# A pipelined vision block on one core: steps moved between ticks, and one fixed bank for the scores

## The chip, the cores and the metric

The kernel runs on one core of a Trainium2 chip. The metric is the device time of one execution in microseconds (us). Five engines work side by side, each on its own instruction stream: PE (matrix multiplications; the profile shows its weight loads apart as PEld), ACT (functions such as exp and relu), DVE (vector operations), POOL (elementwise work) and SP (issues the DMA transfers). They meet only at semaphores: an instruction that waits holds up everything behind it on its own engine.

## What is computed

For each of 8 images (128 channels, 32 x 32 = 1024 pixels), shortened:

```python
x = x + conv_block(ln_c(x))                  # ln_c: over the channels
t = tokens(x)                                # 1024 tokens of 128 channels
x = image(t + peer_ffn(ln_t(t)))

def conv_block(x):
    t = cbs(x, cv1)                          # 1x1 conv, norm, silu
    ys = [t[:, :64], t[:, 64:]]
    for l in range(2):                       # two attention layers
        z = cbs(ys[-1], m_cv1[l])            # 3x3 conv, norm, silu
        q, k, v = qkv(z)                     # 4 heads of 16
        a = softmax(q @ (k + r) / 4)         # 1024 x 1024 for each head
        z = silu(norm(m_cv2[l] @ (a @ v)))
        ys.append(ys[-1] + z)
    return cbs(concat(ys), cv2)              # 1x1 conv, norm, silu

def peer_ffn(x):                             # 8 heads, 64 keys on each of two sides
    sx, sy = top16(keys_x @ q), top16(keys_y @ q)
    s = top16(of all sums sx + sy)           # picks 16 of 16384 experts
    return softmax(s) * gelu(x @ down[picked]) @ up[picked]
```

## The kernel before

The program is one software pipeline, fixed when it is built. Time is cut into *ticks* g. Image i starts 64 ticks after image i - 1 (T_IMG), and each of its steps has a fixed offset o = g - 64 i. An image is in work for some 300 ticks, so four or five images overlap, and the pattern of steps repeats every 64 ticks; *phase* means the tick modulo 64. Each engine is written as a loop over the ticks that issues the steps of that tick in a fixed order, so the order on an engine is set by the tables of offsets and, within a tick, by the order of the loops. Semaphore waits hold the engines together.

**Attention** (layer 0 from offset 0, layer 1 from offset 96; 32 ticks of scores each, and 20 ticks later 32 ticks of shifted scores). In the first part each tick handles one *pair* (128 queries of one head). PE multiplies the queries by the differences of the two halves of the keys (L1206, tile Kd) and then by the first half of the keys (L1212, tile Ks). ACT takes the relu of the first product (L749, tile above). DVE adds the second product and takes the row maximum (L1023, tile mx). In the second part each tick has two shifted matmuls (L1235), whose products ACT exponentiates (two L741, tile P); every second tick PE multiplies by the values (L1246). In most ticks both parts run, for two different attentions. PE's order in a tick is: the pair's two matmuls, the two shifted ones (an *even* and an *odd* one), L1246, then the other steps.

**PSUM banks** for that: the difference product has bank DIF. The score product alternates between the two banks TURN with the pair's number; the even shifted product takes the TURN bank that the scores leave free in that tick, and the odd one has bank SECOND. In a tick the score matmul (L1212) thus waits for the row maximum of the pair before the last one and for the exponential of the last tick's even shifted product; the even shifted matmul waits for the row maxima of all pairs of earlier ticks, and the odd one for the odd exponential before it.

**Chain**: per layer, a 3x3 convolution in six ticks t (t = 0 to 2 conv_rest, L1290; t = 3 to 5 conv_pairs, L1292). Each handles two halves of the image (part 0 and 1), which write different partitions (0 to 63 and 64 to 127) of bank CH. In tick t = 0 a bias matmul (L1288) opens the sum of each half. Then come the query and key products, which POOL, ACT and SP split into three bf16 parts and carry to the layout of the scores; the differences of the keys (tile Fd) are split likewise: POOL L584, L618, L625, and ACT L780, L784. Layer 0's convolution starts at offset -28, layer 1's at 61; the last query and key products (QK_END) are at -20 and 69. At the end of an attention POOL copies the reciprocals of the sums (L591, tile recs), for which PE waits in L1263, and adds the residual (Y, L559), for which the next convolution waits (L1288).

**Close** (cv2), for each half: three matmuls, cv2_a, cv2_b and cv2_c (L1313 to L1315), then tanh on ACT (L801) and two steps on DVE (L1068, L1072), a mean and a variance.

**FFN**: eight tiles of 128 tokens, eight ticks each. Counted from the tile's own start: sims at -4 and -2 (PE L1176, fp32), their copies at -3 and -1 (ACT L702), top-8 and replacements on DVE, the candidates at 4 (POOL L511 and L520, tiles shf and cand), their top-16 (DVE L963, L972, L979, L988) at 5 to 12, three exponentials at 13 on ACT (L712 of the top 16, L715 of all candidates and of the rest), then the difference (POOL L528), the sum (DVE L996), the weights (POOL L534 to L543) and the product. The gelu (ACT L720) needs another function table than the exponentials, which the profile shows as ACT_TABLE_LOAD.

## Time and profile before

| | |
|---|---|
| median of 3 runs | 1802.36 us (1797.09 to 1808.52) |
| profiled execution | 1809.12 us; its span 1807.3 us, mean granted TensorE clock 0.885 |
| PE busy | 1519.1 us (84%), 6366 instructions |
| DVE busy | 1295.0 us (72%), 8682 instructions |
| ACT busy | 1136.3 us (63%), 2203 instructions |
| POOL busy | 636.7 us (35%), 1189 instructions |

The rows below come from that execution. Times are microseconds from the start of the span. A timeline row has the start, the duration, the engine, the line of the kernel and the operation, what it writes and reads, and in brackets how long the engine had been idle before it and whose result ended that. A row of waits has the engine and line that waited, whose result it waited for, the total, how many times, and the longest.

### The profile page before, as it was taken

To read this page: it belongs to the slowest core of one execution; us is meant where nothing else is said; L and a number is where in the kernel's file an instruction comes from. 1 tells how busy PE (TensorE), PEld (TensorE's weight loads), DVE (VectorE), ACT (ScalarE), POOL (GpSimd) and SP (SyncE) were. 2 spreads that over 40 slices of the span, in tenths; PEclk is the share of its full clock that TensorE was granted. 3 is DMA by queue.
4 is the path that set the end of the run, shared out by engine and by line. 5 is a ranking of instruction groups with operands and counts; after the bars stand their busy time and mean duration, and the time that the engine had idled before them with its cause. 6 is when DMAs were issued, how large, how long until landed. Compare 5 with 4: busy or idle time off the path is not lost. (4 is left out here: it accounts for less than half of the span.)

```text
span 1807.3 us, 29870 instructions
## 1 busy us (share of the span) xinstructions
PE 1519.1 (84%) x6366; PEld 496.1 (27%) x6366; DVE 1295.0 (72%) x8682; ACT 1136.3 (63%) x2203; POOL 636.7 (35%) x1189
## 2 busy tenths in 40 slices
PE   6698899999998998999899988998989887878432
PEld 2321232233223332332223232332223222222110
DVE  3340243247788888887888887888888977888886
ACT  1265267676777777776877687768777864366221
POOL 4102112021435334532443344334243344333433
PEclk9578679899999999999999999999999998579655
DMA  2400440403040404030413041302221013000000
GB/s 65 78 19 24 79 65 22 87 23 62 22 88 29 63 16 99 29 62 8 81 55 45 25 82 50 49 25 48 56 45 28 4 51 49 6 25 7 7 1 12
DMA packets 50474, 76.41 MB, mean 42 GB/s; under 512 B 12565, under 2 KB 22393, under 8 KB 50297
## 3 DMA queue, kind: packets, MB, share of 16 engines
q1 hardware_dynamic: 48152, 74.50, 20.3%
q8 instruction: 55, 0.90, 0.2%
q14 instruction: 123, 1.00, 0.2%
q10 hardware_dynamic: 2144, 0.01, 0.1%
HBM read 45.64 MB, written 24.12 MB: 39 GB/s over the span
## 5 line engine op out<-in xcount | busy, mean ns | idle before, releaser
L741 ACT ACTIVATE P<-PS 128x512 f32<-128x512 f32 x1024 | 556.6, 602 | 65.4 <-PE PS L1235 62.5
L1023 DVE CUSTOM_DVE_ANT_0 above<-PS,above 128x512 f32<-128x512 f32 x512 | 355.0, 693 | 303.9 <-ACT above L749 290.7
L749 ACT ACTIVATE above<-PS 128x512 f32<-128x512 f32 x512 | 307.7, 601 | 282.5 <-PE PS L1206 278.8
L1235 PE MATMUL PS<-Qs,Ks 98*128 98x512 bf16 x1024 | 320.4, 393 | 54.5 <-DVE mx L1023 36.4
L1246 PE MATMUL PS<-P,vt 128*32 128x512 f32 x2048 | 290.1, 640 | 2.9 <-ACT P L741 2.7
L1206 PE MATMUL PS<-Kd,Qs 96*128 96x512 bf16 x512 | 214.1, 418 | 42.2 <-ACT above L749 31.0
L1212 PE MATMUL PS<-Ks,Qs 96*128 96x512 bf16 x512 | 211.4, 413 | 25.5 <-ACT P L741 21.4
L1176 PE MATMUL PS<-sim_w,TC 128*128 128x512 f32 x256 | 162.1, 719 | 68.1 <-ACT sim L702 67.6
L948 DVE MATCH_REPLACE8 simr<-srt,sim 128x64 f32<-128x64 f32 x1024 | 201.9, 227 | 0.0
L1235 PEld LDWEIGHTS PS<-Qs,Ks 98*128 98x128 bf16 x1024 | 90.7, 99 | 228.7 <-issue 82.9
L511 POOL TENSOR_TENSOR shf<-srt 128x256 f32<-128x256 f32 x64 | 39.2, 613 | 316.7 <-DVE srt L954 316.7
L1206 PEld LDWEIGHTS PS<-Kd,Qs 96*128 96x128 bf16 x512 | 51.8, 101 | 310.7 <-issue 177.8
L954 DVE MAX8 srt<-simr 128x8 f32<-128x64 f32 x1024 | 136.7, 229 | 0.4
L939 DVE MAX8 srt<-sim 128x8 f32<-128x64 f32 x1024 | 135.9, 217 | 0.7 <-ACT sim L702 0.7
L520 POOL TENSOR_TENSOR cand<-shf 128x64 f32<-128x64 f32 (+5 forms) x448 | 115.1, 294 | 5.0
L948 DVE MATCH_VALUE_LOAD simr<-srt,sim 128x8 f32 x1024 | 100.1, 98 | 0.0
L988 DVE MATCH_REPLACE8 candr<-top,candr 128x50 f32<-128x50 f32 x512 | 94.6, 223 | 0.0
L972 DVE MATCH_REPLACE8 candr<-top,cand 128x50 f32<-128x50 f32 x512 | 92.8, 195 | 0.0
L534 POOL TENSOR_TENSOR wts<-wts,rden 128x400 f32<-128x400 f32 x64 | 54.7, 855 | 98.2 <-DVE rden L998 97.5
L702 ACT ACTIVATE sim<-PS 128x512 f32<-128x512 f32 x128 | 76.9, 601 | 17.3 <-PE PS L1176 17.3
L528 POOL TENSOR_TENSOR wts<-e_all,e_rest 128x400 f32<-128x400 f32 x64 | 66.0, 1031 | 53.8 <-ACT e_rest L715 53.8
L1176 PEld LDWEIGHTS PS<-sim_w,TC 128*128 128x128 f32 x256 | 43.4, 210 | 148.7 <-issue 148.3
(173 smaller groups left out, 2081.5 us busy)
## 6 DMA issues: line engine op xcount, KB each, us to landing
part_scratch<-parts SPq DMA_DIRECT2D x48, 256.0 KB, 2.0
Qs<-part_scratch SPq DMA_DIRECT2D x96, 128.0 KB, 5.0
Ks<-part_scratch SPq DMA_DIRECT2D x96, 128.0 KB, 6.0
Kd<-difference_scratch SPq DMA_DIRECT2D x96, 64.0 KB, 7.9
Y<-Y SPq DMA_DIRECT2D x32, 136.0 KB, 2.4
X<-in_x SPq DMA_DIRECT2D x16, 256.0 KB, 7.3
t_scratch<-F SPq DMA_DIRECT2D x8, 512.0 KB, 3.2
T_res<-t_scratch SPq DMA_DIRECT2D x8, 512.0 KB, 3.8
```

The lines of the kernel that those rows point to most:

```text
L520: last = pool.tensor_tensor(to, a, b2, ALU.add)
L741: act.activation(P[:, done % 2, h, :], PS[:, SECOND if h % 2 else TURN[1 - part], :], ACT.Exp, scale=float(HD) ** -0.5).then_inc(p_ready, 1)
L749: act.activation(above[pair % 2][:, :], PS[:, DIF, :], ACT.Relu).then_inc(above_ready, 1)
L939: last = dve.max(srt[:, t % 2, r, 0:8], sim[:, t % 2, r, :])
L948: last = dve.match_replace(simr[:, r, :], srt[:, t % 2, r, 0:8], sim[:, t % 2, r, :], LOW)
L954: last = dve.max(srt[:, t % 2, r, 8:16], simr[:, r, :])
L1023: dve.tensor_tensor_reduce(out=above[pair % 2][:, :], in0=PS[:, TURN[n % 2], :], in1=above[pair % 2][:, :], scale=1.0, scalar=LEAST, op0=A ...
L1176: pe.matmul(PS[:, FFN, :], TC[i % 2][:, 128 * t:128 * t + 128], sim_w[:, half * HALF:(half + 1) * HALF], start=True, stop=True).then_inc(s ...
L1206: pe.matmul(PS[:, DIF, :], Qs[l][0:SPLIT_ROWS, h, q0:q0 + 128], Kd[l][:, h, :], start=True, stop=True).then_inc(md_ready, 1)
L1212: pe.matmul(PS[:, TURN[n % 2], :], Qs[l][0:SPLIT_ROWS, h, q0:q0 + 128], Ks[l][0:SPLIT_ROWS, h, 0:HALF], start=True, stop=True).then_inc(ma ...
L1235: pe.matmul(PS[:, SECOND if n % 2 else TURN[1 - n // 2 % 2], :], Ks[l][:, h, 128 * c:128 * c + 128], half_of(Qs[l][:, h, :], half), start= ...
L1246: last = pe.matmul(PS[32 * h:32 * h + 32, PV, :], vt[l][:, c, h, :], P[:, done % 2, h, :], start=(c == 0), stop=(c == TILES - 1))
```

## The change

Six things change; the arithmetic stays the same.

1. **Banks.** The score matmul always writes MX[0], and the difference matmul MX[1]; the shifted matmuls alternate between the two banks ST. The score matmul now waits for the row maximum of the pair just before it, and for no exponential. Each shifted matmul waits for the exponential of two products before it, and for no row maximum.
2. **Differences later.** POOL's three difference steps and ACT's two move two ticks later, SP's three stores one tick.
3. **Exponentials apart.** Of the three per tile, that of all candidates goes to tick 8 and that of the top 16 to tick 10; that of the rest stays at 13. Each gets a semaphore of its own.
4. **Sims one tick earlier**, with their copies.
5. **Convolution's first tick**: both bias matmuls come first, then both conv_rest.
6. **Close in two steps**: cv2_a and cv2_b one tick ahead of cv2_c ("early"), and without its wait for y_ready. The variance of the FFN's norm moves one tick later (146 to 147), as does the norm of the next image.

```diff
-GEN, FFN, DIF, TURN, SECOND, CH, PV = 0, 1, 3, (2, 4), 5, 6, 7
+GEN, FFN, MX, ST, CH, PV = 0, 1, (2, 3), (4, 5), 6, 7
...
-        CLOSE = {142: ("close", 0), 144: ("mean", 0), 146: ("var", 0),
-                 158: ("close", 1), 160: ("mean", 1), 162: ("var", 1)}
+        CLOSE = {141: ("early", 0), 142: ("close", 0), 144: ("mean", 0), 147: ("var", 0),
+                 157: ("early", 1), 158: ("close", 1), 160: ("mean", 1), 163: ("var", 1)}
...
-        SIMS, EVACUATE = {-4: 0, -2: 1}, {-3: 0, -1: 1}
+        SIMS, EVACUATE = {-5: 0, -3: 1}, {-4: 0, -2: 1}
...
-        TOP_C, REPLACE_C, NEXT_C, SELECT, EXPS, SUBTRACT, SUM, WEIGHTS, PRODUCT = 5, 6, 7, 12, 13, 14, 15, 16, 17
+        TOP_C, REPLACE_C, NEXT_C, EXPS_ALL, EXPS_TOP, SELECT, EXPS_REST, SUBTRACT, SUM, WEIGHTS, PRODUCT = 5, 6, 7, 8, 10, 12, 13, 14, 15, 16, 17
...
-                        if o == QK_END[l] + 2:
+                        if o == QK_END[l] + 4:
                             difference(k)
...
             def scores(l, a, n):
...
-                pe.matmul(PS[:, DIF, :], Qs[l][0:SPLIT_ROWS, h, q0:q0 + 128], Kd[l][:, h, :],
+                pe.matmul(PS[:, MX[1], :], Qs[l][0:SPLIT_ROWS, h, q0:q0 + 128], Kd[l][:, h, :],
                           start=True, stop=True).then_inc(md_ready, 1)
-                if pair >= 2:
-                    pe.wait_ge(mx_done, pair - 1)
-                if shifted_before(g):
-                    pe.wait_ge(p_ready, 2 * shifted_before(g) - 1)
-                pe.matmul(PS[:, TURN[n % 2], :], Qs[l][0:SPLIT_ROWS, h, q0:q0 + 128], Ks[l][0:SPLIT_ROWS, h, 0:HALF],
+                if pair >= 1:
+                    pe.wait_ge(mx_done, pair)
+                pe.matmul(PS[:, MX[0], :], Qs[l][0:SPLIT_ROWS, h, q0:q0 + 128], Ks[l][0:SPLIT_ROWS, h, 0:HALF],
                           start=True, stop=True).then_inc(ma_ready, 1)
...
                 if n >= 2:
-                    pe.wait_ge(p_ready, n - 1 if n % 2 or n < 4 else n - 3)
-                if n % 2 == 0 and pairs_before(g):
-                    pe.wait_ge(mx_done, pairs_before(g))
-                pe.matmul(PS[:, SECOND if n % 2 else TURN[1 - n // 2 % 2], :], Ks[l][:, h, 128 * c:128 * c + 128], half_of(Qs[l][:, h, :], half),
+                    pe.wait_ge(p_ready, n - 1)
+                pe.matmul(PS[:, ST[n % 2], :], Ks[l][:, h, 128 * c:128 * c + 128], half_of(Qs[l][:, h, :], half),
                           start=True, stop=True).then_inc(st_ready, 1)
...
+                    if t == 0:
+                        for part in range(2):
+                            pe.matmul(PS[HC * part:HC * part + HC, CH, :], conv_bias[:, l, :], ones3[:, :],
+                                      start=True, stop=False)
                     for part in range(2):
...
-                        if t == 0:
-                            pe.matmul(to, conv_bias[:, l, :], ones3[:, :], start=True, stop=False)
...
             def close(i, step, half, g):
...
+                if step == "early":
                     if half == 0:
                         pe.wait_ge(res_in, 32 * (i + 1))
                         pe.wait_ge(y_kept, i + 1)
-                    pe.wait_ge(y_ready, 2 * RANK[1, i] + half + 1)
                     pe.matmul(PS[:, CH, :], cv2_a[:, :], half_of(T_res, half), start=True, stop=False)
                     pe.matmul(PS[:, CH, :], cv2_b[:, :], half_of(y_res, half), start=False, stop=False)
+                elif step == "close":
+                    pe.wait_ge(y_ready, 2 * RANK[1, i] + half + 1)
                     pe.matmul(PS[:, CH, :], cv2_c[:, :], half_of(y_last, half), start=False, stop=True).then_inc(fin_ready, 1)
```

The next rows are PE's instructions in the program around the first tick of a layer 1 convolution, before:

```order
L1206 MATMUL PS<-Kd1,Qs1 128x512
L1212 MATMUL PS<-Ks1,Qs1 128x512
L1235 MATMUL PS<-Qs1,Ks1 128x512 x2
L1288 MATMUL PS<-ones3,conv_bias 64x512
L1290 MATMUL PS<-Y1,conv_rest 64x512
L1288 MATMUL PS<-ones3,conv_bias 64x512
L1290 MATMUL PS<-Y1,conv_rest 64x512
```

And PE's in the changed kernel, at the same tick:

```order
L1214 MATMUL PS<-Kd1,Qs1 128x512
L1218 MATMUL PS<-Ks1,Qs1 128x512
L1239 MATMUL PS<-Qs1,Ks1 128x512 x2
L1290 MATMUL PS<-ones3,conv_bias 64x512 x2
L1296 MATMUL PS<-Y1,conv_rest 64x512 x2
```

The two halves, which took turns between a bias and a conv_rest matmul, now come side by side, as in the convolution's other ticks.

POOL's instructions at the end of an attention half, where PE waits for recs, before (parts, Fd and d_parts are the splitting of keys and differences, wts, w and ws the FFN's weights, shf and cand its candidates):

```order
L613 TENSOR_TENSOR parts<-R,parts 128x512
L584 TENSOR_TENSOR Fd<-F 128x512
L591 COPY recs<-rec 128x512
L618 TENSOR_TENSOR Fd<-Fd,d_parts 128x512
L625 TENSOR_TENSOR d_parts<-Fd,d_parts 128x512
L511 TENSOR_TENSOR shf<-srt 128x256
L520 TENSOR_TENSOR cand<-shf 128x8x16
```

And POOL's in the changed kernel:

```order
L606 TENSOR_TENSOR parts<-R,parts 128x512
L584 COPY recs<-rec 128x512
L577 TENSOR_TENSOR Fd<-F 128x512
L611 TENSOR_TENSOR Fd<-Fd,d_parts 128x512
L503 TENSOR_TENSOR shf<-srt 128x256
L512 TENSOR_TENSOR cand<-shf 128x8x16
```

The copy of recs has moved ahead of the first difference, and the last difference step (L625 before, L618 now) has moved behind the candidates.

ACT's instructions at an FFN tile's tick 13, before (th is a tanh, sq a square):

```order
L764 ACTIVATE th<-PS 64x512
L811 ACTIVATE sq<-xc 128x512
L712 ACTIVATE e_top<-top,rstd 128x128
L715 ACTIVATE e_all<-cand,rstd 128x400
L715 ACTIVATE e_rest<-candr,rstd 128x400
L702 ACTIVATE sim<-PS 128x512
L749 ACTIVATE above<-PS 128x512
L741 ACTIVATE P<-PS 128x512 x2
```

And ACT's in the changed kernel:

```order
L768 ACTIVATE th<-PS 64x512
L788 ACTIVATE d_parts<-Fd 128x512
L815 ACTIVATE sq<-xc 128x512
L718 ACTIVATE e_rest<-candr,rstd 128x400
L753 ACTIVATE above<-PS 128x512
L745 ACTIVATE P<-PS 128x512 x2
```

Ahead of the next tick's relu (above) stand three instructions fewer of the FFN, e_top, e_all and sim, and one more of the differences, d_parts.

## Rows read from the trace of the kernel before

**Rows 1.** Windows: stretch, us; busy and count PE, PEld, DVE, ACT, POOL; PEclk; DMA
```profile
817.00:1006.00 189.00, 173.77 (x785) 57.20 (x786) 157.44 (x1076) 139.82 (x275) 77.17 (x146) 0.96 0.24 49
1496.00:1808.00 312.00, 185.55 (x563) 62.65 (x561) 254.11 (x2087) 123.46 (x235) 117.43 (x257) 0.68 0.07 15
```

**Rows 2.** Waits of PE in the stretch 817 to 1006
```profile
PE PS L1235 <- DVE mx L1023: 4.2, 9, 1.0
PE PS L1206 <- ACT above L749: 2.8, 3, 2.3
PE PS L1212 <- ACT P L741: 2.7, 8, 1.4
PE PS L1263 <- POOL recs L591: 2.3, 2, 2.1
PE PS L1288 <- POOL Y L559: 1.2, 1, 1.2
```

**Rows 3.** Timeline of PE through a convolution's first two ticks
```profile
830.64 0.40 PE L1288 MATMUL PS<-ones,conv_bias 3*64 3x512 bf16 x1
...
833.29 1.12 PE L1176 MATMUL PS<-sim_w,TC 128*128 128x512 f32 x2
...
836.27 1.07 PE L1290 MATMUL PS<-Y,conv_rest 64*64 64x512 f32 x4
837.28 0.39 PE L1206 MATMUL PS<-Kd,Qs 96*128 96x512 bf16 x1
...
838.25 1.07 PE L1246 MATMUL PS<-P,vt 128*32 128x512 f32 x8
```

**Rows 4.** Timeline at the end of an attention half, where recs is due
```profile
936.78 1.26 POOL L584 TENSOR_TENSOR Fd<-F 128x512 f32<-128x512 f32 x1
...
938.65 0.66 PE L1263 MATMUL PS<-ident,recs 128*128 128x128 f32 x4 [2.10 <-POOL recs L591]
...
938.78 1.16 POOL L618 TENSOR_TENSOR Fd<-Fd,d_parts 128x512 f32<-128x512 f32 x1 [0.19 <-ACT d_parts L780]
...
939.33 0.69 DVE L1023 CUSTOM_DVE_ANT_0 above<-PS,above 128x512 f32<-128x512 f32 x1 [1.97 <-ACT above L749]
```

**Rows 5.** Timeline at phase 50: candidates, and the row maximum two ticks on
```profile
876.02 1.79 POOL L520 TENSOR_TENSOR cand<-shf 128x128 f32<-128x128 f32 x7
...
880.46 0.69 DVE L1023 CUSTOM_DVE_ANT_0 above<-PS,above 128x512 f32<-128x512 f32 x1 [1.62 <-ACT above L749]
```

**Rows 6.** Timeline around the three exponentials of an FFN tile
```profile
898.02 0.39 ACT L712 ACTIVATE e_top<-top,rstd 128x128 f32<-128x128 f32 x1
898.31 0.62 ACT L715 ACTIVATE e_all<-cand,rstd 128x400 f32<-128x400 f32 x1
...
900.55 0.69 DVE L1023 CUSTOM_DVE_ANT_0 above<-PS,above 128x512 f32<-128x512 f32 x1 [2.08 <-ACT above L749]
```

**Rows 7.** Waits of DVE in the stretch 1496 to 1808
```profile
DVE th L1068 <- ACT th L801: 12.8, 4, 4.3
DVE above L1023 <- ACT above L749: 8.3, 11, 1.4
```

**Rows 8.** Waits of PE in the whole run
```profile
PE PS L1235 <- DVE mx L1023: 36.4, 71, 2.0
...
PE PS L1212 <- ACT P L741: 21.4, 70, 1.6
```

**Rows 9.** Timeline of PE where ticks hold scores alone (first two, last)
```profile
80.85 0.61 PE L1206 MATMUL PS<-Kd,Qs 96*128 96x512 bf16 x1 [0.26 <-ACT above L749]
...
82.15 0.61 PE L1206 MATMUL PS<-Kd,Qs 96*128 96x512 bf16 x1 [0.26 <-ACT above L749]
...
1588.51 0.61 PE L1206 MATMUL PS<-Kd,Qs 96*128 96x512 bf16 x1 [0.26 <-ACT above L749]
```

**Rows 10.** Timeline behind the gelu, where ACT reloads the exponential's table
```profile
865.83 1.28 ACT L741 ACT_TABLE_LOAD   x1
865.86 0.61 PE L1206 MATMUL PS<-Kd,Qs 96*128 96x512 bf16 x1 [2.29 <-ACT above L749]
```

More of the change, by code:

```diff
@@ L330, in build @@
                           [(T_IMG * i + o, name + ("2" if name != "close" else ""), half, i, None) for i in range(B)
-                           for o, (name, half) in CLOSE.items()])
+                           for o, (name, half) in CLOSE.items() if name != "early"])
         gen_steps = sorted([(T_IMG * i + START[l] + o, "rows", half, i, l) for l, i in ATT for o, half in ROWS.items()] +
@@ L710, in weight_exps, with exps_of_top @@
                     act.wait_ge(w_ready, tt)
+                act.activation(e_all[:, :, :], cand[:, tt % 2, :, :], ACT.Exp,
+                               scale=rstd2[i % 2][:, t:t + 1]).then_inc(ea_ready, 1)
+            def exps_of_top(i, t):
+                tt = TILES * i + t
+                act.wait_ge(c16_ready, tt + 1)
+                if tt >= 1:
                     act.wait_ge(den_done, tt)
@@ L740, in exps @@
                     act.wait_ge(st_ready, n + 1)
-                    act.activation(P[:, done % 2, h, :], PS[:, SECOND if h % 2 else TURN[1 - part], :], ACT.Exp,
+                    act.activation(P[:, done % 2, h, :], PS[:, ST[n % 2], :], ACT.Exp,
                                    scale=float(HD) ** -0.5).then_inc(p_ready, 1)
@@ L748, in positive @@
                     act.wait_ge(mx_done, pair - 1)
-                act.activation(above[pair % 2][:, :], PS[:, DIF, :], ACT.Relu).then_inc(above_ready, 1)
+                act.activation(above[pair % 2][:, :], PS[:, MX[1], :], ACT.Relu).then_inc(above_ready, 1)
             def take_pv(a, half):
@@ L1223, in max_rows, with shifted @@
                 last.then_inc(nt_ready, 1)
-            def shifted(l, a, half, m, g):
+            def shifted(l, a, half, m):
                 c, h = m // HEADS, m % HEADS
@@ L1306, in close @@
             def close(i, step, half, g):
-                pe.wait_ge(*ch_before(g))
-                if step == "close":
+                if step != "close":
+                    pe.wait_ge(*ch_before(g))
+                if step == "early":
                     if half == 0:
@@ L1375, in _ @@
                             half, c, part = attend_at(rel)
-                            shifted(l, a, half, 4 * c + 2 * part, g)
-                            shifted(l, a, half, 4 * c + 2 * part + 1, g)
+                            shifted(l, a, half, 4 * c + 2 * part)
+                            shifted(l, a, half, 4 * c + 2 * part + 1)
                             if weigh_at(rel):
```

58 lines of the change are left out of this document (31 added, 27 removed).

## The prediction, made before the changed kernel was run

> **What bounds the kernel now.** I read the windows first [rows 1]. Between 817 and 1006 us, where the pipeline is full and one image takes about 189 us, PE is busy for 173.77 of 189.00 us, more than any other engine (DVE 157.44, ACT 139.82). So PE bounds the full part, and 189.00 - 173.77 = 15.2 us per image are left to gain from waits. From 1496 us on the images run out: PE is busy for 186 of 312 us and DVE for 254; there the latency of one image's steps and DVE share the bound. PE's waits in the full stretch [rows 2] show no single cause: the even shifted matmul waits for a row maximum 9 times (4.2 us), L1206 for the relu 3 times (2.8), the score matmul for an exponential 8 times (2.7), and POOL's recs and Y cost 2.3 and 1.2. A change that only moves steps can take single stalls of 1 to 2 us away, once per image, eight times in all. Where it shortens PE's own work, it gains in full as long as PE stays the bound. The sum below is made against the profiled execution, 1809.1 us, which is 0.4% above the median of 1802.4; I carry the sum over in proportion.
>
> **The change, part by part.**
>
> *Convolution's first tick.* Before, the two halves take turns: from 830.64 to 833.29, 2.65 us for two bias and two conv_rest matmuls. A later tick of the same convolution, with its two halves side by side, takes from 836.27 to 837.28, 1.01 us, although the matmuls are as many and as long as the two conv_rest of the first tick [rows 3]. So two halves that stand next to each other on different partitions run at once, and if that holds for a bias pair too (0.40 for one alone, at most 0.8 for two in turn), the first tick takes 1.01 + 0.4 = 1.4 to 1.8 us: 0.85 to 1.25 saved. There are 16 such ticks, all on PE: -14 to -20 while PE is the bound, none if the halves don't pair. I take **-17**.
>
> *Differences later.* At the end of one attention half the first difference (1.26 us on POOL) stands ahead of recs; PE waits 2.10 us for recs, and DVE's row maximum in that stretch comes 1.97 us late [rows 4]. The copy of recs now stands ahead, so most of 1.26 us goes: 8 x 1.26 = -10. At phase 50, the other layer's last difference step (1.16, as its sister in [rows 4]) comes ahead of the candidates (1.79 [rows 5]) in the same tick, behind ACT's copy of that tick: the candidates' top-16 on DVE come up to 2 us later. DVE has a gap of 1.62 there, which takes most of it, so 0.4 x 8 = +3 is left; with no cover it would be 8 x 1.16 = +9 more than nothing. Together **-7** (-13 to +4).
>
> *Exponentials apart, sims earlier.* In tick 13 of an FFN tile ACT did e_top and e_all (0.39 and 0.62 us) in front of the next relu, for which DVE then waited 2.08 us [rows 6]. About 1 us of that lies elsewhere now. The exponentials of one tile in eight coincide with other work so that the path shows it; PE's share of the loss is what it waits for Y and for the relu, 1.2 + 2.8 us per image [rows 2]. I take 0.8 per image: **-6.5** (0 to -13).
>
> *Tail.* From 1496 on DVE waits four times for the tanh of the close, 12.8 us or 3.2 each [rows 7]. What lies in such a wait is three matmuls of equal size and a tanh; two of the matmuls are now done a tick ahead. Two thirds of about 2.6 us, four times, is -7. DVE's 11 waits for the relu (8.3 us) lose perhaps half, -4, and behind the last select two exponentials (0.39 + 0.62 [rows 6]) no longer stand ahead of the third, -1; a part of the rest, -1. **-13** (-5 to -22).
>
> *Fixed score bank.* Two waits change places. The score matmul now waits for the last pair's row maximum, and the even shifted matmul no longer does; the even exponential's wait goes the other way. In the whole run 71 even shifted matmuls waited for a row maximum, 36.4 us in all, and 70 score matmuls for an exponential, 21.4 us [rows 8]. The row-maximum wait now stands one matmul earlier: from 837.28 on four matmuls took 0.97 us, about 0.24 each, and so PE does the score matmul behind the wait instead of before it, 71 x 0.24 = +17 if nothing else helps. Against that, the score matmul in those 70 cases starts earlier than before, 0.24 each at most. I take **+6** (0 to +17).
>
> *Ticks with scores alone.* While the pipeline fills and empties, 26 ticks (80.85 the first, 1588.51 the last) hold scores only. They come every 1.30 us, set by the relu's loop through bank DIF [rows 9]. Now the scores have a loop of their own: matmul (about 0.63), row maximum (0.69 [rows 6]), and two handovers of about 0.1: some 1.5 us. 26 x 0.2 to 0.3 gives **+6** (+3 to +8).
>
> *Behind the gelu* ACT reloads the exponential's table, 1.28 us, and PE waits 2.29 us for the relu in that tick already [rows 10]. The reload stood behind the relu; now an e_all (0.62 [rows 6]) of the same tick calls for it ahead of the relu: up to 1.9 us per image, of which the later exponentials get 1.28 back. **+4** (0 to +9).
>
> *Close a tick earlier.* Its early step waits for the step that used bank CH before, now one tick nearer: an ACT and a DVE step (0.6 to 0.7 each) against the four matmuls of a tick (0.97 [rows 3]). **+3** (-3 to +5).
>
> The later variance and norm cost nothing: nothing waits for them within that tick, and at their price of a matmul or two the loss would be under 1 us per image.
>
> Sum: -17 - 7 - 6.5 - 13 + 6 + 6 + 4 + 3 = -24.5. On 1802.4 in proportion: 1802.4 x (1 - 24.5 / 1809.1) = **1778 us**, 1.4% less.
>
> **Rivals.**
>
> *The halves don't pair, or PE's gain turns into waits.* PE is ahead of the relu and the row maximum by little: 9 and 3 waits per image already [rows 2]. If the tick with the convolution is bound by ACT or DVE, the 17 us go into those waits. Then -24.5 + 17 = -7.5, **1795**. For it: DVE is busy for 157 of 189 us, and in [rows 4 to 6] DVE waits, which it would not if it were the bound. Against it: in [rows 3] no wait stands in brackets.
>
> *More than the stalls that I count goes.* The 15.2 us per image that PE idles in the full stretch are many small stalls that one late engine hands to the next. If taking the bunched exponentials and differences apart spares a third of them, 8 x 5 = 40 us, instead of the 13.5 of these two parts, the time is 1778 - 27 = about **1750**. For it: the chain in [rows 4], where one POOL step of 1.26 us shows as a stall of PE and one of DVE. Against it: PE's named waits are only some 13 us of it.
>
> *The fixed score bank makes PE wait in most pairs: slower.* Before, a score matmul could run while the row maximum of the pair before still read its own bank. Now every one of 512 pairs must have its row maximum done before the next score matmul. If PE, shortened elsewhere, runs up to that maximum in each pair, every pair loses a matmul's 0.24 us and as much again in the relay: 512 x 0.24 = 123 us at worst. The other parts without this one sum to -30.5. To be slower by 1% (+18), it must cost 48.5 us, that is 48.5 / 0.24 = 202 pairs against 71 that waited [rows 8]. In between, at some 210 pairs, it ends at about **1822**. For it: DVE does the row maximum amid its FFN steps, and 71 pairs wait already. Against it: in a full tick of 189 / 64 = 2.95 us, matmul and maximum need some 1.5. The Trainium skill speaks for it ("Perfetto Trace Analysis", Optimizing Tensor Performance): independent matmul groups should rotate through different PSUM banks, so that the eviction of one overlaps the matmuls of the next group; the scores give up that rotation, and the shifted ones keep it. The trace bears it out where ticks hold scores alone, as the part on these ticks says; no row of the full stretch does.
>
> **How the numbers follow.** Chances: the sum's case 0.50, the first rival 0.25, more stalls gone 0.15, the fixed bank 0.10. The sum's own range, with about half of the bounds added, is 1763 to 1792. The range reaches to the lower rival and past the 1795 of the first: **1748 to 1803**, which leaves out the slower case and a little below. About 1% is what a measurement can tell from no change here (the three runs lie 0.6% apart): faster means under 1784.3, slower over 1820.4. Faster: 0.66 of the sum's case, 0.15 of the lower one, and a tenth of the first rival: 0.50 x 0.66 + 0.15 + 0.025 = about 0.51; I give 0.53, since bounds of the tail reach further down than up. Slower: 0.08. The rest, 0.39, is within 1%.
>
> **What would show it.** The first tick of a convolution should last 1.4 to 1.8 us instead of 2.65. PE's wait for recs should be gone, and DVE's gap of about 2 us behind the bunched exponentials with it. In the tail DVE's waits for the close's tanh should halve. PE's waits for mx should stand at the score matmul instead of the even shifted one, about 70 of them. Ticks with scores alone should come every 1.5 us. The prediction is wrong if waits for mx rise to 200 or more, if the convolution's tick stays above 2.4 us, or if PE's busy time falls and its idle time grows by as much.

## The result, and the profile after

The changed kernel takes 1732.18 us (median of four; three of them lie between 1730.28 and 1732.64) against 1799.72 for the kernel before: ratio 0.9621, 95% interval 0.956 to 0.9681. That is 68 us less, where 24.5 were forecast, and 16 us below the range. Runs more than 1.5% above the fastest of the same kernel stay out of ratios and means: one of the changed kernel's four (1758.77 us), and seven of the ten with the sims earlier alone, whose median over all ten is 1792.60 us. The head of its page, busy time by engine and the granted clock in 40 slices:

```profile
span 1730.8 us, 28883 instructions
...
PE 1461.1 (84%) x6366; PEld 491.1 (28%) x6366; DVE 1295.1 (75%) x8682; ACT 1139.8 (66%) x2203; POOL 636.7 (37%) x1189
...
PEclk9578689999999998999899989999999889679655
```

DVE, ACT and POOL do the same work in the same time; PE is busy for 1461.1 us instead of 1519.1 with the same 6366 matmuls. Now the two stretches that answer to [rows 1], one image of the full part and the end (windows; the two do not cut at exactly the same ticks):

```profile
792.00:976.50 184.50, 170.32 (x788) 57.87 (x788) 158.00 (x1077) 140.72 (x276) 77.15 (x146) 0.95 0.26 51
1429.00:1731.00 302.00, 183.84 (x590) 63.20 (x590) 260.96 (x2158) 130.40 (x246) 127.92 (x273) 0.69 0.08 19
```

PE's waits in that image, which answer to [rows 2]:

```profile
PE PS L1218 <- DVE mx L1031: 5.8, 10, 1.4
PE PS L1214 <- ACT above L753: 5.7, 4, 3.8
PE PS L1290 <- POOL Y L552: 0.9, 1, 0.9
PE PS L1267 <- POOL recs L584: 0.7, 1, 0.7
```

The wait for recs fell from 2.3 to 0.7 us. The wait for the row maximum stands at the score matmul (L1218) now. The wait of L1214 for the relu grew, with a single one of 3.8 us. PE's waits in the whole run, beside [rows 8]:

```profile
PE PS L1218 <- DVE mx L1031: 64.2, 123, 1.7
PE PS L1214 <- ACT above L753: 44.1, 50, 3.8
...
PE PS L1184 <- ACT sim L695: 25.9, 9, 6.9
PE PS L1267 <- POOL recs L584: 16.3, 9, 5.7
```

The convolution's first tick, beside [rows 3] (timeline of PE):

```profile
794.77 0.40 PE L1290 MATMUL PS<-ones,conv_bias 3*64 3x512 bf16 x2
795.10 1.08 PE L1296 MATMUL PS<-Y,conv_rest 64*64 64x512 f32 x4
796.11 0.39 PE L1214 MATMUL PS<-Kd,Qs 96*128 96x512 bf16 x1
```

From 794.77 to 796.11 it lasts 1.34 us instead of 2.65. The gelu's tick, beside [rows 10]:

```profile
826.82 1.28 ACT L704 ACT_TABLE_LOAD   x1
...
828.12 0.63 ACT L704 ACTIVATE e_all<-cand,rstd 128x400 f32<-128x400 f32 x1
...
829.29 0.61 PE L1214 MATMUL PS<-Kd,Qs 96*128 96x512 bf16 x1 [3.85 <-ACT above L753]
```

The table load and e_all now stand ahead of the relu, and PE's stall there is 3.85 us instead of 2.29. Ticks with scores alone, beside [rows 9], and DVE's waits at the end (1429 to 1731), beside [rows 7]:

```profile
80.10 0.63 PE L1214 MATMUL PS<-Kd,Qs 96*128 96x512 bf16 x1
81.10 0.61 PE L1218 MATMUL PS<-Ks,Qs 96*128 96x512 bf16 x1 [0.37 <-DVE mx L1031]
81.50 0.63 PE L1214 MATMUL PS<-Kd,Qs 96*128 96x512 bf16 x1
```

```profile
DVE above L1031 <- ACT above L753: 6.4, 5, 2.9
...
DVE th L1076 <- ACT th L805: 0.7, 1, 0.7
```

These ticks come every 1.40 us instead of 1.30, and the score matmul waits for the row maximum in them. In the end stretch such a tick still takes 1.30 us (L1214 at 1498.77 and 1500.07). The waits for the close's tanh are gone (12.8 us to 0.7).

**How the runs are read.** Spans of one kernel differ between executions by up to 1.6%, and its mean granted clock differs the other way: the product of the two is steadier. For the kernel before it is 1596 to 1609 us in all its 65 runs beside the parts, while the spans go from 1783 to 1812. So beside each ratio (to the kernel before on the same chip) I give the mean of this product, called *span at full clock*, and of the clock. I read the first as the PE time that the program takes at full clock, and the clock as what stretches it. It is a product and not a measured span: time that PE idles at the lower clock counts half in it.

| kernel | ratio (95% interval) | span at full clock, us | mean clock |
|---|---|---|---|
| before | 1 | 1602 | 0.889 to 0.893 |
| changed | 0.9621 (0.956 to 0.9681) | 1535 | 0.888 |
| before + convolution | 0.9865 (0.9794 to 0.9936) | 1577 | 0.888 |
| before + banks | 1.0119 (1.0055 to 1.0182) | 1612 | 0.885 |
| before + exponentials apart | 1.0000 (0.9946 to 1.0053) | 1588 | 0.881 |
| before + sims earlier | 0.9845 (0.9757 to 0.9934) | 1566 | 0.883 |
| before + exponentials and sims | 0.9874 (0.9791 to 0.9958) | 1559 | 0.880 |
| before + differences later | 1.0001 (0.9968 to 1.0034) | 1597 | 0.889 |
| before + close, variance, norm | 0.9948 (0.9909 to 0.9987) | 1584 | 0.884 |
| before + early close alone | 0.9988 (0.9934 to 1.0041) | 1596 | 0.889 |
| changed, convolution as before | 0.9814 (0.9754 to 0.9875) | 1556 | 0.882 |
| changed, banks as before | 0.9532 (0.9466 to 0.9597) | 1529 | 0.893 |
| changed, exponentials as before | 0.9691 (0.9613 to 0.9769) | 1547 | 0.889 |
| changed, sims as before | 0.9631 (0.9572 to 0.9689) | 1544 | 0.892 |
| changed, differences as before | 0.9736 (0.9649 to 0.9823) | 1537 | 0.878 |
| changed, close as before | 0.9722 (0.9652 to 0.9791) | 1549 | 0.887 |
| changed, close as before, late norms | 0.9697 (0.9622 to 0.9773) | 1552 | 0.890 |
| changed, e_all at tick 9 | 0.9612 (0.9541 to 0.9684) | 1532 | 0.889 |
| changed, banks as before, e_all at 9 | 0.9450 (0.9365 to 0.9534) | 1530 | 0.903 |
| the same, differences as before | 0.9557 (0.9494 to 0.9619) | 1528 | 0.889 |

### The profile page after: what moved, and what is told of

Its sections match the earlier page's. It is cut to its first block, busy times and chain, and to the rows that moved or that the text cites. A ratio compares the mean times of both kernels' runs of the same rounds, so it can differ in the third digit from the quotient of the medians.

```text
span 1730.8 us, 28883 instructions
## 1 busy us (share of the span) xinstructions
PE 1461.1 (84%) x6366; PEld 491.1 (28%) x6366; DVE 1295.1 (75%) x8682; ACT 1139.8 (66%) x2203; POOL 636.7 (37%) x1189
## 4 chain that ended last, share of the span: by engine, by line
PE 35%; DVE 18%; issue 14%; POOL 9%; ACT 7%; DMA 0%; POOLq 0%; DVEq 0%; ACTq 0%
PE PS L1250 6%; PE PS L1239 5%; PE PS L1184 4%; DVE simr L956 4%; PE PS L1214 3%; DVE above L1031 3%; DVE srt L947 3%; PE PS L1218 3%; POOL cand L512 3%; PE PS L1296 2%; DVE srt L962 2%; ACT P L745 2%; PE PS L1298 2%; ACT above L753 2%; DVE candr L980 1%
## 5 line engine op out<-in xcount | busy, mean ns | idle before, releaser
L1031 DVE CUSTOM_DVE_ANT_0 above<-PS,above 128x512 f32<-128x512 f32 x512 | 350.8, 685 | 243.6 <-ACT above L753 222.4
L1239 PE MATMUL PS<-Qs,Ks 98*128 98x512 bf16 x1024 | 324.2, 396 | 10.6 <-ACT P L745 6.4
L1218 PE MATMUL PS<-Ks,Qs 96*128 96x512 bf16 x512 | 211.9, 414 | 66.0 <-DVE mx L1031 64.2
L1214 PE MATMUL PS<-Kd,Qs 96*128 96x512 bf16 x512 | 213.4, 417 | 54.2 <-ACT above L753 44.1
L1239 PEld LDWEIGHTS PS<-Qs,Ks 98*128 98x128 bf16 x1024 | 100.3, 100 | 163.4 <-ACT P L745 41.0
L1214 PEld LDWEIGHTS PS<-Kd,Qs 96*128 96x128 bf16 x512 | 51.6, 101 | 327.2 <-issue 211.8
L1218 PEld LDWEIGHTS PS<-Ks,Qs 96*128 96x128 bf16 x512 | 51.1, 100 | 180.0 <-DVE mx L1031 145.8
L971 DVE MAX8 top<-cand 128x8 f32<-128x50 f32 x512 | 63.5, 197 | 34.5 <-POOL cand L512 34.5
L956 DVE MATCH_VALUE_LOAD simr<-srt,sim 128x8 f32 x1024 | 82.6, 81 | 0.0
```

The source lines that it names most:

```text
L956: last = dve.match_replace(simr[:, r, :], srt[:, t % 2, r, 0:8], sim[:, t % 2, r, :], LOW)
L1031: dve.tensor_tensor_reduce(out=above[pair % 2][:, :], in0=PS[:, MX[0], :], in1=above[pair % 2][:, :], scale=1.0, scalar=LEAST, op0=ALU.add ...
L1214: pe.matmul(PS[:, MX[1], :], Qs[l][0:SPLIT_ROWS, h, q0:q0 + 128], Kd[l][:, h, :], start=True, stop=True).then_inc(md_ready, 1)
L1218: pe.matmul(PS[:, MX[0], :], Qs[l][0:SPLIT_ROWS, h, q0:q0 + 128], Ks[l][0:SPLIT_ROWS, h, 0:HALF], start=True, stop=True).then_inc(ma_ready, 1)
L1239: pe.matmul(PS[:, ST[n % 2], :], Ks[l][:, h, 128 * c:128 * c + 128], half_of(Qs[l][:, h, :], half), start=True, stop=True).then_inc(st_rea ...
```

## The experiments

Three theories stood against each other in the first runs. A: the parts' gains add up. B: the fixed score bank carries the gain. C: the gain comes only when several stalls go together. A fourth came up on the way, D: a stall that is left over costs more than its length, since the granted clock falls behind it.

A difference of two ratios is given in us of the 1800 of the kernel before.

**The convolution's order alone**, in the kernel before:

```diff
+                    if t == 0:
+                        for part in range(2):
+                            pe.matmul(PS[HC * part:HC * part + HC, CH, :], conv_bias[:, l, :], ones3[:, :],
+                                      start=True, stop=False)
...
-                        if t == 0:
-                            pe.matmul(to, conv_bias[:, l, :], ones3[:, :], start=True, stop=False)
```

> Only the order of the convolution's first tick is changed in the kernel before (both bias matmuls, then both conv_rest). Theory A, the parts' gains add up: 16 first ticks, 1.3 us less each, and up to twice that where the granted clock is half (four of them lie in the fill), gives 1799.7 - 21 to - 26, about 1776 (ratio 0.987). Theory B, the fixed score bank carries the gain and the convolution's time only turns into waits of PE: within 5 us of the kernel before, and PE's busy time falls by 20 us while its waits for mx and for the relu grow by as much. Theory C, the gain comes only when several stalls go together: 0 to -12 us.

Measured 0.9865, some 24 us, and 25 us at full clock. Its full part (ticks 160 to 480, five images and ten convolutions), beside the same ticks of the kernel before (windows; the kernel before first):

```profile
441.83:1379.85 938.02, 857.90 (x3890) 281.06 (x3891) 784.02 (x5373) 698.71 (x1371) 382.95 (x727) 0.97 0.24 48
```

```profile
422.54:1346.70 924.16, 845.35 (x3890) 278.79 (x3891) 783.69 (x5373) 698.92 (x1371) 382.98 (x727) 0.97 0.25 49
```

PE's busy time falls by 12.6 us for ten convolutions, and the stretch by 13.9 at the same clock. So shorter PE work shortens this stretch one to one. The rest of the 24 lies mostly in the fill, where part of the convolutions runs at a clock of 0.5: there the busy time of conv_rest alone falls from 32.87 to 20.66 us for five convolutions, 2.4 each, against 10.8 for the ten of the full part. Theory A holds for this part.

**The banks alone**, in the kernel before:

```diff
-GEN, FFN, DIF, TURN, SECOND, CH, PV = 0, 1, 3, (2, 4), 5, 6, 7
+GEN, FFN, MX, ST, CH, PV = 0, 1, (2, 3), (4, 5), 6, 7
...
-                if pair >= 2:
-                    pe.wait_ge(mx_done, pair - 1)
...
+                if pair >= 1:
+                    pe.wait_ge(mx_done, pair)
```

> Only the banks are changed in the kernel before (score product always MX[0], shifted ones in turn in ST). The prediction had +6 for full ticks and +6 for ticks with scores alone. Theory A, parts add up: 0 to +12 us (ratio 1.000 to 1.007), the waits for mx stand at the score matmul, about 100 to 125 of them. Theory B, the banks carry the gain: -20 to -40 us (ratio 0.978 to 0.989), since the even shifted matmul no longer waits for the row maximum (36.4 us in 71 waits, and some 10 us more that hide behind the end of the score matmul). Theory C: between -5 and +5.

Measured 1.0119, some 21 us slower; the interval (1.0055 to 1.0182) leaves out 1. Theory B falls. PE's wait in that run (L1202 is the score matmul there):

```profile
PE PS L1202 <- DVE mx L1015: 90.3, 160, 1.7
```

160 waits of 90.3 us, against 71 of 36.4 us at the even shifted matmul in [rows 8]; the exponential's 70 waits (21.4 us) are gone for it. At full clock the banks cost 10 us, and the clock is lower besides.

**Banks as before in the changed kernel** (the same edit undone):

> The changed kernel with the banks as before (scores alternate between the TURN banks). Theory A, the banks cost about 21 us there too: about 1711 us, 0.950 of the kernel before, the best of all. Theory B', the fixed bank costs alone, but pays once the ticks are even, since the two shifted matmuls stand behind no row maximum: 1735 to 1765 (0.964 to 0.980). Even case: within 6 us of the changed kernel's 1732.

1712.64 us, 0.9532 beside 0.9621: 16 us faster than the changed kernel, near what A gives. The intervals overlap; at full clock it is 6 us, beside 10 alone. Both comparisons put the fixed score bank on the side of loss.

**The exponentials apart, the sims earlier, and both**, in the kernel before:

```diff
-        SIMS, EVACUATE = {-4: 0, -2: 1}, {-3: 0, -1: 1}
+        SIMS, EVACUATE = {-5: 0, -3: 1}, {-4: 0, -2: 1}
...
-                        if x_ == EXPS:
-                            weight_exps(i, t)
+                        if x_ == EXPS_ALL:
+                            exps_of_all(i, t)
...
```

> Only the three exponentials of an FFN tile are taken apart (ticks 8, 10 and 13) in the kernel before. Theory A: about -2 us per image in the full part and some in the tail, together -12 to -20 us (ratio 0.989 to 0.993); DVE's gaps of 2 us behind the bunched exponentials go. Theory B: 0 to -6. Theory C: 0 to -8 alone, more only together with the sims one tick earlier.

> Only the sims and their copies come one tick earlier in the kernel before. Theory A, parts add up: -15 to -30 us (ratio 0.983 to 0.992), since 67.6 us of PE's waits in 33 places are for the copy of sim, about half of them in the tail. Theory C: -8 to +3, and most of those waits turn into others.

> The exponentials apart and the sims one tick earlier, together, in the kernel before. Alone they measured 1.000 (interval to 0.995) and 0.9845. In span times mean granted clock, which is steady for each kernel, they took 16 and 36 of 1603 us. Theory A, parts add up: 52 us less in that product, about 1550, and the time 0.965 to 0.985 by the clock granted. Theory C, they do more together than the sum: product under 1540. If they meet the same stall: product 1560 to 1567, ratio 0.98 to 0.99.

Apart they take 15 and 37 us off the span at full clock, together 44, so they partly meet the same stalls. The ratios are 1.000, 0.9845 and 0.9874. One reason why the exponentials alone give no time stands behind the gelu, where e_all now meets the table load: in each of the full part's five images PE waits 4.23 us for the relu there, and 3.85 us with both parts, where [rows 10] had 2.29. The first of them in the run with the exponentials alone:

```profile
490.76 0.61 PE L1222 MATMUL PS<-Kd,Qs 96*128 96x512 bf16 x1 [4.23 <-ACT above L761]
```

The run with both shows where the time falls less than the product; its full part (ticks 160 to 480) and its end (from tick 480), then the end of the kernel before:

```profile
444.28:1381.34 937.06, 871.88 (x3891) 285.17 (x3891) 785.63 (x5373) 700.50 (x1371) 383.36 (x727) 0.94 0.24 48
1381.34:1783.30 401.96, 269.88 (x1018) 88.36 (x1018) 349.58 (x2804) 210.23 (x400) 163.30 (x351) 0.78 0.08 19
```

```profile
1379.85:1807.30 427.45, 284.16 (x1018) 92.39 (x1018) 351.54 (x2805) 209.05 (x401) 163.56 (x351) 0.76 0.07 18
```

In the full part the clock fell from 0.97 to 0.94: 938.02 x 0.97 = 909.9 against 937.06 x 0.94 = 880.8, so 29 us at full clock, 5.8 per image, came to nothing in time. The end is 25.5 us shorter, and that is the whole gain of this execution. It is the longest of its four (1785 us; the others took 1768), so in the others some of the 29 came through. In the end PE had waited for the copies of the sims, before (first row, 1380 to 1808) and with both parts (second):

```profile
PE PS L1176 <- ACT sim L702: 61.7, 21, 11.1
```

```profile
PE PS L1192 <- ACT sim L703: 27.2, 8, 6.9
```

That the shorter waits are what shortens the end is not shown. In the changed kernel with the sims as before they are back, and its end (from tick 480) lasts 407.79 us, against 408.66 in the changed kernel:

```profile
PE PS L1184 <- ACT sim L695: 49.8, 12, 8.9
```

**The same two parts undone in the changed kernel:**

> The changed kernel with the three exponentials together at tick 13 as before. Alone they gave nothing (ratio 1.000). Theory A: no change against the changed kernel, 1732 plus or minus 6. Theory C, in the changed kernel they are worth something because the sims no longer wait behind them: 1745 to 1765.

> The changed kernel with the sims and their copies where they were. Alone this part measured 0.9845, with the exponentials 0.9874. Theory A: 1732 + 22 to 28, about 1757. Theory D: 1765 to 1780. If the exponentials apart already cover it: 1732 to 1742.

Exponentials as before: 0.9691, 13 us slower, near what theory C gave, though the intervals overlap. Sims as before: 0.9631, no difference that the intervals tell (9 us at full clock). So most of what the sims gain alone is covered by the exponentials and the rest in the changed kernel; the 22 to 28 us that A gave did not show.

**The close in two steps, and its two halves:**

```diff
-        CLOSE = {142: ("close", 0), 144: ("mean", 0), 146: ("var", 0),
+        CLOSE = {141: ("early", 0), 142: ("close", 0), 144: ("mean", 0), 147: ("var", 0),
...
```

> Only the close is made in two steps (with the later variance and norm) in the kernel before. The prediction had -8 to -11 in the tail, from four waits of DVE for the close's tanh, and +3 in the full part. Theory A: -6 to -12 us (ratio 0.993 to 0.997), DVE's waits for that tanh fall from 34.6 us in 16 to under 12 in all. Theory B and C: -4 to +4, the waits go but the tail is bound by DVE and POOL behind them.

> The close in two steps in the kernel before, but with the variance and the norm where they were. The whole part took 0.9948 of the time, and 19 us of the product of span and clock. The prediction put the later variance and norm at nothing and the gain into the tail: then this kernel measures the same as that part, product 1582 to 1588. If the later norm is what helps: product 1595 to 1603.

> The changed kernel with the close in one step, and the variance and norm where they were. Alone this part measured 0.9948. Theory A: 1732 + 9, about 1741. Theory D: 1745 to 1760. If it only helps where the sims are late: 1732 plus or minus 5.

> The changed kernel with the close in one step as before, but with the later variance and norm kept. With the whole part undone the changed kernel took 1749 instead of 1732 (0.9722). Alone in the kernel before, the early step without the later variance and norm gave nothing (0.9988). If the later variance and norm carry the part: 1732 plus or minus 6. If the early step does: 1743 to 1752.

In the kernel before the whole part gave 0.9948 and the early step alone 0.9988. In the changed kernel the part is worth 0.9722 - 0.9621, some 18 us, and with the later norms kept but the close in one step it is 0.9697. The intervals overlap; at full clock it is 14 and 17 us, and every run of the two kernels without the early step lies above those of the changed one (1546 to 1557 against 1533 to 1537). So in the changed kernel the early step carries the part, and in the kernel before it gives next to nothing. In time the later variance and norm can't be told (0.9948 beside 0.9988, 0.9697 beside 0.9722). At full clock they take 12 us in the kernel before (1584 beside 1596, as that run's text put it for the case that they help) and nothing in the changed kernel (1549 beside 1552).

**The differences alone, and undone in the changed kernel:**

```diff
-                        if o == QK_END[l] + 2:
+                        if o == QK_END[l] + 4:
                             difference(k)
```

> Only the key differences come later (POOL, ACT two ticks, SP one) in the kernel before. With the convolution at -24, the close at -9, the exponentials at 0 and the banks at +21 each alone, -56 us are left for the differences, the sims and what the parts do together. Theory A, parts add up: the differences give -15 to -30 (ratio 0.983 to 0.992), PE's waits for recs (26.1 us in 17) fall by 10 or more. Theory C, stalls go only together: -10 to +3, since the row maximum that came 2 us late behind the relu is late for the bunched exponentials too.

> The changed kernel with the differences where they were. Alone this part measured 1.000. Theory A, it does nothing: 1732 plus or minus 8. Theory D, the parts gain more together than alone because each stall left over (here recs, 2.1 us) is one behind which the granted clock falls: 1740 to 1755, at a mean clock lower by 0.003 or more, and PE's waits for recs back at 24 to 27 us in about 16.

Alone 1.0001; undone in the changed kernel 0.9736, 21 us slower. At full clock the two changed kernels take the same, 1537 and 1535 us; the mean clock is 0.878 against 0.888. So what the differences are worth there lies in the clock, theory D of that expectation. How much it is stays loose: the intervals overlap, and the four runs of the changed kernel alone spread from 0.869 to 0.889.

**The convolution undone in the changed kernel:**

> The changed kernel with the convolution's first tick as before. Alone this part measured 0.9865, 24 us, and 26 in the product of span and clock. Theory A: 1732 + 24, about 1756. Theory D: 1760 to 1770. If shorter PE work turns into waits in even ticks: 1732 to 1745.

0.9814 beside 0.9621: 35 us slower than the changed kernel, more than the 24 alone; 21 us at full clock, and the rest again in the clock (0.882).

**e_all at tick 9.** The stall of 3.85 us behind the gelu is something that the change brought in. One number moves e_all out of that tick:

```diff
-        TOP_C, REPLACE_C, NEXT_C, EXPS_ALL, EXPS_TOP, SELECT, EXPS_REST, SUBTRACT, SUM, WEIGHTS, PRODUCT = 5, 6, 7, 8, 10, 12, 13, 14, 15, 16, 17
+        TOP_C, REPLACE_C, NEXT_C, EXPS_ALL, EXPS_TOP, SELECT, EXPS_REST, SUBTRACT, SUM, WEIGHTS, PRODUCT = 5, 6, 7, 9, 10, 12, 13, 14, 15, 16, 17
```

> The changed kernel with the exponential of all candidates at tick 9 instead of 8, so that it no longer comes in the gelu's tick between the gelu and the next relu. Where it stands now, PE waits 3.85 us for the relu in that tick, against 2.29 before. If that stall is real loss: 1.6 us per image and, since the granted clock falls right behind it, a little more: -10 to -20 us, 1712 to 1722. If it is made up later in the image: within 5 us of the changed kernel's 1732.

> The changed kernel with the banks as before (1712.6 alone) and the exponential of all candidates at tick 9. If both stand apart from each other: 1692 to 1705, the fastest of all. If the stall behind the gelu is made up later: about 1712.

In the changed kernel 0.9612 beside 0.9621: not told apart. With the banks as before 0.9450 and 1692.65 us, against 0.9532 and 1712.64: the fastest of all, 1.8% under the changed kernel (0.9450 / 0.9621). Against the banks alone the intervals overlap; the medians are 20 us apart. The tick behind the gelu in that run:

```profile
632.69 0.58 ACT L761 ACTIVATE above<-PS 128x512 f32<-128x512 f32 x1
...
633.28 1.28 ACT L753 ACT_TABLE_LOAD   x1
...
633.32 0.39 PE L1222 MATMUL PS<-Kd,Qs 96*128 96x512 bf16 x1 [1.91 <-ACT above L761]
```

The relu is ahead of the table load again, and the stall is 1.91 us instead of 3.85. The span at full clock is the same with e_all at 8 and at 9 (1529 and 1530); the mean clock rose from 0.893 to 0.903.

**The differences taken out of the fastest kernel.** Here the question of the clock is put alone:

> The fastest kernel so far (banks as before, exponential of all candidates at tick 9; 0.945 of the kernel before, product of span and granted clock 1530, mean clock 0.903), with only the differences back where they were, so that recs stands behind a difference on POOL again and PE stalls about 1.9 us for it once per image. Theory D, the stall costs little by itself but the granted clock falls behind it: product 1528 to 1540, mean clock 0.885 to 0.897, ratio 0.953 to 0.965, and in each full image a stretch at clock 0.5 right behind PE's wait for recs. Theory A, the stall costs its own length, 8 x 1.9 = 15 us: product 1540 to 1548 at a clock of 0.900 to 0.906. Or nothing, as the part alone in the kernel before: ratio 0.940 to 0.949.

0.9557 beside 0.9450, 1528 us at full clock, mean clock 0.889: the numbers that theory D gave. The intervals overlap. The stall and the clock around it (windows ahead of it, behind it, and after that; then the timeline of PE):

```profile
712.00:721.80 9.80, 6.54 (x37) 2.15 (x30) 7.79 (x57) 7.22 (x16) 8.54 (x11) 1.00 0.29 108
721.90:725.20 3.30, 3.30 (x6) 1.13 (x5) 3.23 (x19) 1.47 (x4) 1.96 (x3) 0.50 0.18 42
725.40:735.00 9.60, 9.60 (x52) 3.98 (x51) 7.83 (x50) 7.64 (x16) 4.15 (x10) 1.00 0.04 9
```

```profile
721.00 0.66 PE L1279 MATMUL PS<-ident,recs 128*128 128x128 f32 x4 [2.03 <-POOL recs L592]
721.49 1.49 PE L1353 MATMUL PS<-X,mean_w 128*128 128x512 f32 x2
722.78 1.92 PE L1192 MATMUL PS<-sim_w,TC 128*128 128x512 f32 x2
...
726.86 1.12 PE L1353 MATMUL PS<-X,mean_w 128*128 128x512 f32 x2
```

PE waits 2.03 us for recs. Behind that the granted clock is 0.50 (1.2 GHz) and the two matmuls of L1192, which in [rows 3] (L1176 there) end in 1.12 us, take 1.92. The same place in the fastest kernel:

```profile
701.97 0.66 PE L1279 MATMUL PS<-ident,recs 128*128 128x128 f32 x4 [0.81 <-POOL recs L592]
702.46 1.02 PE L1353 MATMUL PS<-X,mean_w 128*128 128x512 f32 x2
```

The wait is 0.81 us, and the matmul behind it has its full speed, 1.02 us. The Trainium skill ("Perfetto Trace Analysis", Matmul Optimizations) says that the matmul engine scales its power with its utilization, so that matmuls should run back to back; these rows agree, with 2.03 us of idle time ahead of the lower clock.

Three counts limit what this shows. First, the wait for recs comes in each of the full part's five images, and the clock falls at or behind all five; but that is 17 us of the 68 us at the lower clock in that part (425.65 to 1327.29), and at half the clock it costs at most 8.5. The part is 16.0 us longer than in the fastest kernel (901.64 against 885.59), and the fill 15.5 (425.65 against 410.11), where no wait for recs is longer than 1.0 us. Second, in each image the clock also falls behind a wait of 0.85 us for Y, which has the same length in the fastest kernel, and there the clock stays full. In the rows here PE's instructions of the 10 us ahead are the same too (the run without the later differences first):

```profile
686.00 0.40 PE L1302 MATMUL PS<-ones,conv_bias 3*64 3x512 bf16 x2 [0.85 <-POOL Y L560]
...
687.79 1.06 PE L1251 MATMUL PS<-Qs,Ks 98*128 98x512 bf16 x2
```

```profile
669.78 0.40 PE L1302 MATMUL PS<-ones,conv_bias 3*64 3x512 bf16 x2 [0.85 <-POOL Y L560]
...
671.56 0.60 PE L1251 MATMUL PS<-Qs,Ks 98*128 98x512 bf16 x2
```

Third, in the kernel before, where the wait for recs is 2.10 us, the clock falls at or behind three of five, and behind two it stays full:

```profile
750.43 0.66 PE L1263 MATMUL PS<-ident,recs 128*128 128x128 f32 x4 [2.10 <-POOL recs L591]
750.92 1.02 PE L1333 MATMUL PS<-X,mean_w 128*128 128x512 f32 x2
```

So moving the differences changes where the clock falls, but the length of one stall does not settle whether it does, and the lower clock at recs accounts for at most a quarter of the 34.5 us between these two executions (1722.3 and 1687.8). What brings the rest stays open.

## Why the prediction was wrong

The direction was right, the size was not: 1778 was forecast, with 1748 as the low end, and 1732 measured. The step that failed is the term for the exponentials and the sims, with the bound that it took from PE's visible waits; and the sum had no term for the granted clock. What the runs showed in its place: these two parts alone give 23 us, 44 at full clock, and all parts together some 33 us more than the sum of their gains alone.

- **What bounds the kernel.** "PE bounds the full part" held: 12.6 us less of PE work gave 13.9. But the 15.2 us per image were not all that waits could give back. In the full part the changed kernel does the same 3890 matmuls at the same mean clock 0.97 in less busy time:

```profile
418.78:1322.14 903.36, 830.29 (x3890) 280.34 (x3891) 785.03 (x5373) 700.73 (x1371) 383.01 (x727) 0.97 0.25 50
```

  857.90 - 830.29 = 27.6 us, of which the convolution explains 12.6. The other 15 I take to be waits that the profile counts as busy: in [rows 3] L1206 is shown 0.39 us long, and the whole row of four such matmuls lasts 0.97, so each is shown longer than its turn, and a wait of the next that is shorter than the rest of it shows as busy. The Trainium skill ("Perfetto Trace Analysis", Tensor Engine Instruction) says that a matmul's end is an estimate of the profiler, and these rows agree with it. The starts bear it out: behind L1206 and L1212 at full clock, what lies between 0.22 us and the shown end before the next matmul starts adds up to 27 us in the full part before, 15 in the changed kernel, and 17 there with the banks as before.

- **Convolution, -17.** Right in mechanism: 1.34 us instead of 2.65, which is 1.31 less, just above the bound of 1.25. Mis-sized: 24 us alone, as the bias pair costs hardly more than one and the fill's convolutions run at half clock.

- **Exponentials apart, sims earlier, -6.5: the step that failed.** It took 0.8 us per image from the waits that [rows 2] name, and its own upper bound was 13 us. The two together, alone, measured -23 us (0.9874), 44 at full clock: 5.8 per image in the full part at full clock, and 25.5 us in the end. The term had 0.8 us per image where PE's visible idle time alone fell by 3 (from 80.1 us in five images to 937.06 - 871.88 = 65.2); the rest of the 5.8 lay inside the busy time. On the end the sum put no price for these parts, though PE waited 61.7 us for sims there; that this wait is the cause is not shown, since the same wait returns with the sims as before and costs nothing there.

- **Tail, -13.** From tick 480 on the changed kernel takes 408.66 us instead of 427.45, 18.8 less. That lies within the term's range of 5 to 22, but by luck and not for the reason given. The waits for the tanh went as forecast, and yet the close's early step alone gave 0.9988, and the whole close part alone shortened this stretch by 2.6 us (427.45 to 424.87). The sims and the exponentials alone give it 25.5 us. In the changed kernel it stays at 405.81 us with the exponentials as before and at 407.79 with the sims as before, so which part gives it there stays open.

```profile
1322.14:1730.80 408.66, 280.91 (x1018) 92.39 (x1018) 350.17 (x2804) 210.23 (x400) 163.48 (x351) 0.74 0.08 19
```

- **Differences, -7.** PE's wait for recs fell from 26.1 us in 17 waits (the whole run) to 16.3 in 9, the -10 of the text. The part was worth nothing alone and some 21 us in the changed kernel, and that went through the granted clock, which the sum had no term for.

- **Fixed score bank, +6.** The sign was right and the size was not: 21 us alone, 16 in the changed kernel. The waits did not stay at about 70 but rose to 123, and to 160 alone. The slower rival had the right mechanism; it did not reach the 202 waits from which it would have decided, but a wait cost more than its 0.24 us (90.3 us in 160, 0.56 each).

- **Scores alone, +6.** 1.40 us per tick in the first ones, between the 1.30 before and the 1.5 forecast, and 1.30 as before in the end: at most 26 x 0.1 = 2.6 us. (The ticks that [rows 9] call the first two have two others ahead of them, with L1206 at 78.28 and 79.56.)

- **Gelu, +4.** The stall grew by 3.85 - 2.29 = 1.56 us per image in the full part, 12 us if all eight were alike, above the bound of 9. Moving e_all by one tick gave some 15 us where the banks were as before (0.9532 to 0.9450, with intervals that overlap), by way of the clock, and nothing to be measured where they were not.

- **Early close, +3.** Wrong in the changed kernel, where it gains some 14 us (0.9697 to 0.9621) and 17 at full clock.

- **Rivals.** The first fell: the convolution's gain did not turn into waits. The second, 1750, came nearest. It asked for 5 us per image of PE's waits; of the visible ones 1.4 went in the full part (938.02 - 857.90 = 80.1 us idle before, 903.36 - 830.29 = 73.1 after, for five images), and the 15 us inside the busy time make 3 more. That one late engine hands a stall to others is not shown by it: the differences, which gain in the changed kernel and not alone, do so in the clock.

Of the 68 us, the parts alone sum to about 35 (convolution 24, exponentials with sims 23, close 9, differences 0, banks -21); 1803 - 35 = 1768 would have lain within the range. The other 33 appear only with the parts together. At full clock the parts sum to more than the whole: 25 + 44 + 18 + 5 - 10 = 82 against 67. So it is not that the parts save more of PE's time together. Alone, several of them had a lower clock granted (0.880 to 0.885), and together they had it back (0.888, and 0.903 in the fastest). That the clock falls behind a stall that is left over is shown for recs, for a small part of the time; for the rest the cause of the clock stays open.

## What to carry to other kernels

Where PE is the bound, a stall can cost more than its length, as the granted clock often falls behind it, though not each time (behind three of five waits of 2.10 us, and behind all five of 2.03 us in another kernel). A part that gives nothing by itself may be worth something beside others, so put the product of span and granted clock beside each time, since it is steadier than the time. A short wait of a matmul is hidden in the busy time of the one before; compare the busy time of the same matmuls in two kernels to see it. And give a product that another engine reads each tick two banks if there are two: here one cost 16 to 21 us, 6 to 10 of them at full clock.

## What the runs showed of the hardware

The span of one kernel differs with the granted clock: with the sims earlier, one execution took 1757 us at a clock of 0.892 and two 1782 at 0.878 and 0.879, all 1565 to 1567 us at full clock. A wait of 0.85 us of PE for Y was followed by a clock of 1.00 in one kernel and of 0.50 in another, in five images of each; what decides it, no run here shows. Matmuls on the two halves of the partitions ran at once only where they stood next to each other in PE's order: bias, conv_rest, bias, conv_rest took 2.65 us, and bias, bias, conv_rest, conv_rest 1.34.
